# Output stage of a cross-attention: when the second half's sums are inverted, where the output weights are split, and how many loads bring the inverse rows

**Profile.** How to read it: one execution, slowest core, us unless ns; L and a number is a source line. 1 busy time by engine, 2 the same in 40 slices (tenths; PEclk the granted TensorE clock), 3 DMA queues, 4 the chain that set the end, 5 groups by cost and what they waited for, 6 DMA issues and landing times. The chain is left out here.

```text
span 1779.0 us, 32014 instructions
## 1 busy us (share of the span) xinstructions
PE 1673.3 (94%) x9230; PEld 1381.5 (78%) x9230; DVE 1472.0 (83%) x2944; ACT 1238.3 (70%) x2238; POOL 192.7 (11%) x190
## 2 busy tenths in 40 slices
PE   6899999999999999999999999999798649999995
PEld 4678888888888888888888888887455439999995
DVE  6799999899989999899989999888345657888882
ACT  4677877878778787787777877867325336777772
POOL 0000000000000000000000000004002241222222
PEclk9999999999999999999999999999898869999998
DMA  8822231222222222222222233012653067878761
GB/s 289 310 65 79 65 91 56 77 76 76 81 63 83 69 80 71 80 63 78 71 75 78 63 90 93 26 36 69 219 167 114 31 207 214 232 208 233 214 180 21
DMA packets 178962, 199.83 MB, mean 112 GB/s; under 512 B 23744, under 2 KB 138704, under 8 KB 178896
## 3 DMA queue, kind: packets, MB, share of 16 engines
q1 hardware_dynamic: 173808, 192.94, 35.1%
q0 software_dynamic: 5088, 6.07, 2.1%
HBM read 153.98 MB, written 44.99 MB: 112 GB/s over the span
## 5 line engine op out<-in xcount | busy, mean ns | idle before, releaser
L913 ACT ACTIVATE s<-score,rnow 128x512 f32<-128x512 f32 (+1 forms) x416 | 286.6, 689 | 248.6 <-PE score L147 244.2
L145 PE MATMUL score<-qsh,tl 128*128 128x512 f32 (+1 forms) x832 | 331.6, 399 | 7.3 <-DVE tl L986 5.7
L146 PE MATMUL score<-qsl,th 128*128 128x512 f32 (+1 forms) x832 | 326.2, 392 | 0.0
L145 PE MATMUL acc<-ph,cl 128*128 128x512 f32 (+1 forms) x832 | 324.7, 390 | 1.4 <-DVE pl L955 1.4
L147 PE MATMUL score<-qsh,th 128*128 128x512 f32 (+1 forms) x832 | 325.8, 392 | 0.0
L146 PE MATMUL acc<-pl,ch 128*128 128x512 f32 (+1 forms) x832 | 324.4, 390 | 0.0
L147 PE MATMUL acc<-ph,ch 128*128 128x512 f32 (+1 forms) x832 | 324.1, 390 | 0.0
L949 DVE TENSOR_TENSOR s<-s,misc 128x512 f32<-128x512 f32 (+1 forms) x416 | 281.8, 677 | 9.1 <-PE misc L864 7.9
L955 DVE TENSOR_TENSOR pl<-s,ph 128x512 fp32r<-128x512 f32 (+1 forms) x416 | 286.8, 690 | 2.1 <-ACT ph L891 1.9
L891 ACT ACTIVATE ph<-s 128x512 fp32r<-128x512 f32 (+1 forms) x416 | 259.3, 623 | 6.3 <-PE acc L147 6.1
L896 ACT ACTIVATE s<-s 128x512 f32<-128x512 f32 (+1 forms) x416 | 258.7, 622 | 2.4 <-DVE s L949 2.4
(11 more groups left out here) (251 smaller groups left out, 2904.1 us busy)
## 6 DMA issues: line engine op xcount, KB each, us to landing
raw<-in_ctx_in SPq DMA_DIRECT2D x192, 128.0 KB, 2.1
turned<-in_turned_in SPq DMA_DIRECT2D x48, 512.0 KB, 3.7
wr<-in_W SPq DMA_DIRECT2D x45, 512.0 KB
queries_scratch<-stage SPq DMA_DIRECT2D x32, 512.0 KB, 3.8
qr<-queries_scratch SPq DMA_DIRECT2D x64, 256.0 KB, 3.5
outputs_scratch<-o SPq DMA_DIRECT2D x64, 256.0 KB, 2.9
at<-outputs_scratch SPq DMA_DIRECT2D x16, 1024.0 KB, 7.2
wr<-in_Wg SPq DMA_DIRECT2D x15, 1024.0 KB
```

The lines of the kernel that those rows point to most:

```text
L145: pe.matmul(out, wl, mh, start=first, stop=False, **more)
L146: pe.matmul(out, wh, ml, start=False, stop=False, **more)
L913: act.activation(s[0:n, u, t, :], score[0:n, slot(0, u, t) % 2, :], ACT.Copy, scale=rnow[0:n, t:t + 1]).then_inc(copied, 1)
```

**Timings so far.**

| | us |
|---|---|
| median of 3 runs | 1784.28 |
| span of the profiled execution | 1779.0 |
| TensorE busy in it | 1673.3 (94%) |
| VectorE busy in it | 1472.0 (83%) |
| TensorE busy, 1254.00 to 1259.20 | 0.00 of 5.20 |
| TensorE busy, 1259.20 to 1272.20 | 6.52 of 13.00 |
| TensorE busy, 1282.00 to 1332.00 | 49.96 of 50.00 |
| SyncE's last issue in the loop's block: the stores of `o` | 1257.48 to 1258.63 |

**Reference program.**

```python
    ctx = _layernorm(context, ln_g, ln_b)
    q = x @ Wq
    kv = ctx @ Wkv
    k, v = jnp.split(kv, 2, axis=-1)
    ...
    sim = jnp.einsum('bhid,bhjd->bhij', q, k) * scale
    attn = jax.nn.softmax(sim, axis=-1)
    out = jnp.einsum('bhij,bhjd->bhid', attn, v)
    out = out.transpose(0, 2, 1, 3).reshape(B, Nq, INNER)
    return out @ Wo
```

**Change tried.** Three things. The output weights' high and low parts are made in the last steps of the attention loop, in the memory of the first queries' parts, and no longer at the start of the output stage. The inversion of the second half's sums stands in VectorE's order behind the first pair of heads, no longer ahead of it. The inverse rows come in two loads, one for even and one for odd rows, in place of eight.

```diff
@@ class Outputs
     def load_rows(self, sp, IV, half):
         sp.wait_ge(self.parts_out, 16 * (half + 1))
         sp.wait_ge(self.whose_made, 1)
-        for p in range(PAIRS // 2):
-            for hh in range(2):
-                r = 2 * p + hh
-                sp.dma_start(self.rows[r:r + 1, half, :].rearrange("k (b t) -> k b t", t=NQ),
-                             IV[half * PAIRS // 2 + p:half * PAIRS // 2 + p + 1, :, hh * NQ:(hh + 1) * NQ]
-                             ).then_inc(self.parts_in, 16)
+        for hh in range(2):
+            sp.dma_start(self.rows[hh:PAIRS:2, half, :].rearrange("k (b t) -> k b t", t=NQ),
+                         IV[half * PAIRS // 2:(half + 1) * PAIRS // 2, :, hh * NQ:(hh + 1) * NQ]
+                         ).then_inc(self.parts_in, 16)
...
+def output_parts(first):
+
+    return tuple(a[:, :, :, :].rearrange("p u c n -> p (u c n)").rearrange("p (k d) -> p k d", k=PAIRS)
+                 for a in (first.high, first.low))
@@ attend, block.sync
                 sp.wait_ge(outs.wo_in, 16)
-                sp.wait_ge(outs.parts_in, 16 * PAIRS)
+                sp.wait_ge(outs.parts_in, 32)
@@ attend, block.scalar
+                    if ends(k.unit(KT + LAG - 2), 1):
+                        act.wait_ge(outs.wo_in, 16)
+                        act.wait_ge(scored, KT * UNITS)
+                        act.activation(output_parts(first)[0], output_weights(cx), ACT.Copy).then_inc(outs.wo_high, 1)
@@ attend, block.vector
                     if ends(k.unit(KT + LAG - 7), 1):
                         outs.invert(v, 0)
+                    if ends(k.unit(KT + LAG - 1), 1):
+                        v.wait_ge(outs.wo_high, 1)
+                        v.tensor_tensor(output_parts(first)[1], output_weights(cx),
+                                        output_parts(first)[0].bitcast(F32), ALU.subtract).then_inc(outs.wo_low, 1)
@@ project_out, block.scalar
                 high_parts(0)
-                act.activation(woh[:, :, :], wo[:, :, :], ACT.Copy).then_inc(wo_high, 1)
@@ project_out, block.vector
                 low_parts(0)
-                outs.invert(v, 1)
-                v.wait_ge(wo_high, 1)
-                v.tensor_tensor(wol[:, :, :], wo[:, :, :], woh[:, :, :].bitcast(F32), ALU.subtract).then_inc(wo_low, 1)
                 for p in range(PAIRS):
                     for t in range(2):
...
+                    if p == 0:
+                        outs.invert(v, 1)
                     if p == 2:
                         low_parts(1)
```

More of the change, by code:

```diff
@@ L268, in __init__ @@
         self.weights_in, self.wo_in, self.row_in, self.folded = sem("weights_in"), sem("wo_in"), sem("row_in"), sem("folded")
+        self.wo_high, self.wo_low = sem("wo_high"), sem("wo_low")
         self.ones_made, self.first_cut, self.both_cut = sem("ones_made"), sem("first_cut"), sem("both_cut")
@@ L999, in step, with project_out @@
                         outs.invert(v, 0)
+                    if ends(k.unit(KT + LAG - 1), 1):
+                        v.wait_ge(outs.wo_high, 1)
+                        v.tensor_tensor(output_parts(first)[1], output_weights(cx),
+                                        output_parts(first)[0].bitcast(F32), ALU.subtract).then_inc(outs.wo_low, 1)
                 clock(v, step)
-def project_out(nc, res_x, cx, OT, IV, outs, earlier, spent):
+def project_out(nc, res_x, cx, first, OT, IV, outs, earlier, spent):
     with ExitStack() as ctx:
@@ L1009, in project_out @@
         sem = collecting(nc, ctx, spent)
-        wo, at, at_in = output_weights(cx), outs.at, outs.at_in
+        at, at_in = outs.at, outs.at_in
         wf = value_weights(cx).rearrange("p c h d -> p c (h d)")
         sb("held", [P, HELD], F32)
-        woh = sb("woh", [P, PAIRS, DIM], F32R)
-        wol = sb("wol", [P, PAIRS, DIM], F32R)
+        woh, wol = output_parts(first)
         vh = sb("vh", [P, 2, TOK], F32R)
@@ L1024, in project_out @@
         i_made, i_copied, v_scaled = sem("i_made"), sem("i_copied"), sem("v_scaled")
-        wo_high, wo_low = sem("wo_high"), sem("wo_low")
         v_made, v_high, v_low, out_made, added = (sem("v_made"), sem("v_high"), sem("v_low"), sem("out_made"),
@@ L1077, in _ @@
                     if p == 0:
-                        pe.wait_ge(wo_low, 1)
+                        pe.wait_ge(outs.wo_low, 1)
                     for i in range(TT):
@@ L1094, in high_parts @@
                 def high_parts(half):
-                    act.wait_ge(outs.parts_in, 16 * PAIRS * (half + 1))
+                    act.wait_ge(outs.parts_in, 32 * (half + 1))
                     act.activation(irh[:, half, :], outs.rows[:, half, :], ACT.Copy).then_inc(parts_high, 1)
                 high_parts(0)
-                act.activation(woh[:, :, :], wo[:, :, :], ACT.Copy).then_inc(wo_high, 1)
                 for p in range(PAIRS):
@@ L2165, in layer @@
                    outs, spent, spent2)
-            project_out(nc, res_x, cx, OT, IV, outs, spent2, spent3)
+            project_out(nc, res_x, cx, first, OT, IV, outs, spent2, spent3)
         self_attention(nc, res_x, ident, halfpow, Wqkv, WoT, XG)
```

**Effect.** New time over old: 0.9948, so faster.

The changed kernel takes 1775.65 us (median of 6 runs, 1772.9 to 1778.69), the kernel before 1785.35 us beside it (6 runs, 1780.94 to 1788.75). The ratio is 0.9948 with a 95% interval of 0.9936 to 0.9961, that is 9.3 us less, 7.0 to 11.4 within the interval (one minus the ratio, times 1785.35).

A forecast was written before the change was run, and what follows sets the result against it. With TensorE busy without a gap from 1282 to 1332, only waits at the output stage's start could shrink: 2.4 (barrier) + 5.6 (VectorE) + 2.0 (clock) = 10.0 us, predicting 1774.3 us, range 1770.5 to 1779.5.

The forecast's parts named there:

- the third term: Ahead of the second pair: TensorE idle about 1 us, not 6.55, so its value matmuls run faster than 5.69 us; 2.0 us counted.
- The barrier, forecast 2.4 us: Output stage's start: two row loads issue in about 1.25 us, not 5.00, so stores of o and stage start 2.4 us earlier.
- VectorE, forecast 5.6 us: First product of values and inverses: could run at 1265.90, not near 1271.6, once sums' wait, inversion and weights' split leave the path.
- The early split, forecast to cost nothing in the drain: Loop's drain: the weights' split moves to idle stretches of ScalarE and VectorE and should cost nothing.
- The clock, forecast 2.0 us: Second pair's sixteen value matmuls: 5.69 us after 6.55 us idle, 3.65 later; with about 1 us idle, 2.0 us less.
- The loads of the third pair, forecast to cost 0 to 3 us: Third pair's 1 MB loads: issued only about 2.5 us earlier while their user comes 10 us earlier; may cost 0 to 3 us.
- The feared case: Barrier: two row loads land some 15 us later than eight did, and it waits; 1791.7 us. Chance of slower 0.02.

**Why the prediction was right.**

The kernel got 9.3 us faster (ratio 0.9948, 0.9936 to 0.9961; 1775.65 us measured, 1774.3 forecast, 10.0 us of gain in the sum). The main cause is VectorE's order. Before the change it stood on the second half's sums until 1268.34, inverted them and split the output weights before it touched the first pair's product, whose inputs had been ready since 1265.90; the product started at 1271.53. With the inversion moved behind the first pair, and nothing else, the kernel took 1778.27 us, 7.0 us less than the kernel before (4.3 to 9.8), and the product started as soon as its inputs were there.

The forecast added up what the stage would lose, the stretch from the end of the loop's last copy of `o` to the first final add. In the profile it lost 10.85 us: 2.59 up to TensorE's first matmul, 0.43 in the first pair, 5.60 of VectorE's wait, 1.53 in the second pair and 0.70 behind it. That the sum came so near is in part luck: the third term was 0.5 us too high, the first pair and the weights' memory were not counted and made up for it, and another execution of the same program lost 7.91 us. Point by point:

- **The barrier, forecast 2.4 us.** Eight row loads in a row kept SyncE from issuing the last stores. Measured: from the copy of `o` to TensorE's first matmul 4.16 us before and 1.57 after, 2.59 us less. The 4.16 us are the longest of five profiles with eight loads; the four others, of kernels with other parts of the change, have 3.44 to 3.68, so two loads are worth 1.9 to 2.6 us there. With the two loads alone the kernel took 1781.4 us, 3.4 us less: more than the barrier's share, since the stores' landing also sets when the sums come (9.70 in place of 13.30 us behind the copy), and VectorE still waited for those. With the other two parts in place, putting the eight loads back cost TensorE 2.1 us at the barrier and no time that shows (1777.2 us, 9.8 us under the kernel before). A rule of the Trainium skill's page "DMA: Bandwidth & Descriptors", section "Rules for kernel authors", is to coalesce many small transfers. The trace agrees, 1.45 us of issuing against 5.00; here it was the issuer's time that counted, ahead of the stores.
- **VectorE, forecast 5.6 us.** From ScalarE's copy to the product it was 5.63 us before and 0.03 after, 5.60 less. The forecast put the inversion's wait and the weights' split into one sum. The runs divide it: with both other parts in place, the split put back to its old place and memory left that wait at 0.03 us and the stage within 0.7 us (65.03 against 64.32 us), since it then hides under the first pair's matmuls. Alone, with the inversion still ahead of it, moving the split took 2.1 us off the product's wait, and the kernel took 1781.97 us, 2.9 us less. With the whole change and only the inversion put back ahead, the wait was 3.0 us. The times of the three parts alone add up to 13.3 us (3.4 + 7.0 + 2.9) against 9.3 together; each is uncertain by 2 to 3 us, and it is these waits that show that the parts shorten the same one.
- **The early split, forecast to cost nothing in the drain.** No cost shows: both its steps ended before the copy of `o`, and that copy ended at 1254.8 to 1259.1 in nine profiles with the early split and at 1255.0 to 1259.6 in five without.
- **The clock, forecast 2.0 us, the least certain term.** The step was that TensorE, idle for only 1 us ahead of the second pair, would keep its clock and run the pair's value matmuls in 3.65 us. In one profile of the changed kernel it kept the clock, but the sixteen took 4.15 us from first to last (two groups of 1.94 with a wait of 0.28 between): from the first product to the copy for the second pair it took 5.59 us against 7.12 before, 1.53 less. In another profile of the same program it did not keep it: 6.79 us (1265.09 to 1271.88), only 0.3 less, and the first pair was slower too (from its first matmul to the copy 7.35 us, against 5.67 in the other profile and 6.10 before). The stage thus took 64.3 or 67.3 us, 10.9 or 7.9 us less than before's one profile, and the measured 9.3 lies between them. In nine profiles of kernels with the inversion behind the first pair, TensorE stood idle there for 0.94 or 0.95 us; the clock held in seven and fell in two. So the forecast took as sure, and at too high a price, what is a matter of the execution. The Trainium skill's page "TensorE: Matmul & The Clock Gate" says in Part 1 that the number of matmuls at the low clock is run-variable for one and the same kernel; these two profiles agree.
- **The weights' memory, not forecast.** Kept in the first queries' memory, the split weights let the last pairs run a little faster: 38.37 us in place of 38.93 from the third pair's value matmuls to the eighth's. With that memory alone, the weights made at the old place, it was 38.45. The cause was not looked for further.
- **The loads of the third pair, forecast to cost 0 to 3 us.** They cost nothing in the two profiles of the change. How much room they had is not shown. When 8 matmuls whose result nobody reads kept the clock up for the first pair (3.65 in place of 4.99 us), TensorE waited 2.09 us for the sixth of the 1 MB loads in the profiled execution, the granted clock was 0.52 in the stretch from 1276 to 1286, and the stage took 70.0 us; that was the slowest of six executions, with a median of 1776.91 us.
- **The feared case, row loads that land 15 us later with the barrier waiting for them,** did not occur: TensorE started 1.57 us behind the copy of `o`.

What lies outside the stage hid part of the gain in the profiles (5.0 us between the two spans, 10.85 within the stage). From the first final add to the end the same program took 453.7 and 448.3 us. The seven profiles with the inversion behind the first pair and nothing changed behind the stage took 448.3 to 453.7 us, the five with it ahead 445.9 to 450.9; four of those five are of executions 1.7 to 5.7 us under their kernel's median, so the profiles alone do not show whether the change costs something there. The times speak against it: with the inversion moved alone the stage lost 7.52 us and the kernel 7.0.

The same reading led to a faster kernel. With the change, the fifth 1 MB load issued ahead of the sums' loads, and unread matmuls that keep TensorE busy at the barrier and ahead of the self-attention, the kernel took 1770.7 us, ratio 0.9922 (0.9907 to 0.9937) to the kernel before. The early load alone gave nothing (1775.88 us), and the unread matmuls without it 1773.41 us, which the intervals do not tell apart from 1770.7.

**What to carry to other kernels.**

An instruction that waits for a transfer holds back all that stands behind it on its engine; put it behind the work whose inputs are ready, and only then ask whether what stood beside it needs to move at all. Parts that shorten the same wait do not add up, so price each with the others in place as well as alone. Read a term of the sum from more than one execution where a wait or the clock varies between them. After a gain, look at which transfer now lands just in time: the next gain may run into it and lose in some executions more than it won.

**What the runs showed of the hardware.**

The granted clock of one program differs between executions around short idle stretches. Ahead of the first pair TensorE was idle for 2.6 us, and sixteen value matmuls took 4.99 us in one execution and 6.66 in another, against 3.65 at the full clock; ahead of the second, 0.95 us of idle time was followed by the full clock in one and by half of it (0.50, that is 1.2 of 2.4 GHz) in the other (of nine profiles with that idle time, seven and two). With the time ahead of the first pair filled down to 0.78 us of idle time by matmuls whose result nobody reads, the first pair ran at the full clock in all three profiles that had them. Placing the same moving operand in other memory changed the pace of matmuls of 256 columns (0.12 us from one to the next, partly 0.11 after), for 0.5 us over five pairs of heads (38.93 or 38.94 us in four kernels, 38.37 to 38.46 in seven of eight). A second place where TensorE was kept busy, ahead of the self-attention, let sixteen transposes take 1.97 us in place of 4.01 and 3.62 in the two profiles without.
